# A retention layer with a ternary feed-forward on one core: the first tile's k and q are made apart, loads are issued in another order, one small product and one residual sum change place

## The chip, the cores and the metric

The kernel runs on 1 core of one Trainium2 chip. The metric is device time in microseconds (us) of one execution, lower is better. In the trace, PE is TensorE (PEld its weight loads), DVE is VectorE, ACT is ScalarE, POOL is GpSimd and SP is SyncE; SPq and ACTq are the queues on which SP and ACT issue transfers (DMAs).

## What is computed

x is 4 sequences of 512 tokens with 128 channels, all float32. The reference, cut to what matters:

```python
q, k, v = (proj(Wq), proj(Wk), proj(Wv))            # 16 heads of 8
q, k = _apply_rope(q, cos, sin), _apply_rope(k, cos, sin)
qk = jnp.einsum('bhtd,bhsd->bhts', q, k) * (1.0 / np.sqrt(DH)) * decay[None]
out = group_norm(jnp.einsum('bhts,bhsd->bhtd', qk, v))   # per head
x = _layernorm(x + out @ Wo.T)
h = _bitlinear(x, w_fc) + gate * (x @ v.T @ fast_b.T @ u.T)   # ternary weights plus a rank 16 product
r = jnp.maximum(h, 0.0)
x = _layernorm(x + _bitlinear(r * r, w_proj))
```

## The kernel before

The 2048 tokens are 16 tiles of 128, four to a sequence. Every engine has its program written out by hand in one block, runs it in order, and meets the others only at counted semaphores. After a start-up part, each engine's program goes through 16 slots: slot s makes the running sums of tile s, and in the same slot later stages of tiles s-1, s-2, s-4 and s-5 (group norm, output projection, hidden layer, second projection). Tiles 11 to 15 (called `ta` to `te`) finish in a tail behind the last slot.

The decay is put into the cos and sin tables, so that no mask over token pairs is needed. For each tile PE makes q and k (`project_qkv`, L858) and v (`project_v`, L873); DVE multiplies q and k with the tables (`rotary`, L643 and L645), POOL adds the two products (`rotary_sum`, L325), ACT copies v out of PSUM (`v_out`, L470), and POOL forms all products of k and v per token (`outer`, L340). PE sums them over tokens with a triangle (`running_sums`, L911), DVE multiplies by q (`times_q`, L661) and sums (`sum_d`, L670). The state that is carried from tile to tile is added up by PE (`add_state`) and masked by DVE (`state_out`, L679). For tile 0 DVE makes the first half of the outer product itself (`outer_first`, L710).

Start: the SP queue is given the loads of x, the tables, the feed-forward weights and the token rows, in that order; the ACT queue is given six loads (w_qk, w_v_centre, two parts of the masks, w_on, small) ahead of ACT's first computation. The masks are the triangle (`tri`), `row_centre`, the identity and the head blocks. PE first runs products on zeros (`warm`), then `project_first` (tile 0). In slot 0 PE also makes `out_weights` (L1007, out of w_on and row_centre) and `fast_weights` (L1018, out of small). ACT goes through `norm_factors` (L545), `out_weights_out` (L550), `fast_out` (L559), `weight_sums` (L524, on the feed-forward weights) and then the slots; in slot 1 it also makes the signs (L531) and the spread scales (L539). In slot 2 PE multiplies the state of tile 1 with q of tile 2 (`inter`, L917), which needs ACT's `qT_out` (L409) of that slot; its L932 turns tile 0's normalised output, made by POOL in L355.

Tail: for the tiles 13, 14 and 15 (`tc`, `td`, `te`) DVE makes z, the residual sum behind the feed-forward (`ffn_residual`, L724); ACT squares z and takes the root (`layer_norm_root`, L476 and L479); DVE takes the reciprocal (`layer_norm_rstd`, L701); and the result is scaled and stored, tile 15 last (L764). `relu_squared_last` (L758) is the square of the last hidden tile, in two halves; L1000 and L987 are the second projections.

Of the kernel before, what the change touches and what calls it, by code (L numbers as in the profile page):

```python
# [32 lines left out]
B, T, C = 4, 512, 128  # L33
H = 16
DH = C // H
P = 128
# [6 lines left out]
CV = H * DE  # L43
# [3 lines left out]
N_ROT = 4 * C  # L47
# [31 lines left out]
def build(nc, x_t, x_rows, w_qk, w_v_centre, w_o_norm, w_ffn, small, consts, out):  # L79
# [7 lines left out]
    with ctx:  # L87
# [97 lines left out]
        ld_x = [sem(f"ld_x{b}") for b in range(B)]  # L185
        ld_x_first = sem("ld_x_first")
        ld_rows = [sem(f"ld_rows{b}") for b in range(B)]
# [87 lines left out]
        def _(sp):  # L275
# [38 lines left out]
        def _(pool):  # L314
# [4 lines left out]
            def rotary_sum(t):  # L319
                pool.wait_ge(s_rot, t + 1)  # L320
                if t >= 3:
                    pool.wait_ge(s_prod, 2 * (t - 2))
                    pool.wait_ge(s_qT_ps, later(t - 3))
                    pool.wait_ge(s_state_ps, earlier(t - 3))
                nc.gpsimd.tensor_tensor(out=qk[:, t % 3, :], in0=rot_c[:, t % 2, :], in1=rot_s[:, t % 2, :],  # L325
                                        op=ALU.add).then_inc(s_qk, 1)

            def outer(t):

                h0 = H_FIRST if t == 0 else 0  # L330
                pool.wait_ge(s_qk, t + 1)
# [27 lines left out]
            def layer_norm_2_scale(t):  # L359
# [4 lines left out]
                if t >= 4:  # L364
                    pool.wait_ge(stored[t % 4], 16 * (t // 4))
                nc.gpsimd.tensor_scalar(x2[:, t % 4, :], z[:, t % 4, :], row_1_rstd(t), row_2_rstd(t),
                                        ALU.mult, ALU.mult).then_inc(s_x2, 1)

            rotary_sum(0)
            outer(0)  # L370
            rotary_sum(1)
# [20 lines left out]
        @block.scalar  # L392
        def _(act):
            act.dma_start(wqkvT[:, 0:2 * C], w_qk).then_inc(ld_qk, 16)
            act.dma_start(w_vc_sb[:, :], w_v_centre).then_inc(ld_vc, 16)
            act.dma_start(masks_sb[:, 0:2 * P], consts[:, n_tables:n_tables + 2 * P]).then_inc(ld_tri, 16)
            act.dma_start(masks_sb[:, 2 * P:n_masks], consts[:, n_tables + 2 * P:n_tables + n_masks]).then_inc(ld_masks, 16)
            act.dma_start(w_on_sb[:, :], w_o_norm).then_inc(ld_on, 16)
            act.dma_start(small_sb[:, :], small).then_inc(ld_small, 16)
# [133 lines left out]
            def spread_scales(lo, hi):  # L533

                act.wait_ge(s_limits, 4)
                act.wait_ge(ld_masks, 16)
                act.wait_ge(ld_tri, 16)
                for m in range(lo, hi):
# [24 lines left out]
            out_weights_out()  # L563
            fast_out()
            weight_sums()
            for s, t1, t2, t3, t4 in slots():
# [44 lines left out]
                if t3 is not None and s < NT - 1:  # L611
                    relu_out(t3)
                if s == 1:
                    out_weights_norm_out()
# [19 lines left out]
        def _(dve):  # L634
            def rotary(t):
# [4 lines left out]
                if t < TPB:  # L640
                    dve.wait_ge(ld_tables[t], 16)
                qk_ps = bank_qkv[:, 0:2 * C]
                nc.vector.tensor_tensor(out=rot_c[:, i, :], in0=qk_ps, in1=by_token[:, j, 0:2 * C], op=ALU.mult)  # L643
# [3 lines left out]
                                        in1=by_token[:, j, 2 * C:4 * C].rearrange("p (g a b) -> p g a b", a=2, b=DH // 2),  # L647
                                        op=ALU.mult).then_inc(s_rot, 1)

            def groups(t):  # L650
                return prod[:, t % 2, :].rearrange("p (g d) -> p g d", d=DH + 1)

            def times_q(t, n):

                lo, hi = (0, H_FIRST) if n == 0 else (H_FIRST, H)
                hh = hi - lo
                dve.wait_ge(s_cum, 2 * t + n + 1)
                q_b = heads(qk[:, t % 3, lo * DH:hi * DH]).unsqueeze(2).to_broadcast([P, hh, DE, DH])
                dst = groups(t)[:, lo * DE:hi * DE, 0:DH].rearrange("p (h e) d -> p h e d", h=hh)
# [13 lines left out]
            def state_out(t):  # L673

                n = earlier(t)
                dve.wait_ge(s_state_ps, n)
                if later(t) >= 2:
# [25 lines left out]
            def outer_first():  # L703

                dve.wait_ge(s_qk, 1)
                dve.wait_ge(s_vm, 1)
# [79 lines left out]

            nc.vector.memset(pe_warm[:, :], 0.0).then_inc(s_pe_warm, 1)
            rotary(0)
            outer_first()
# [3 lines left out]
            dve.wait_ge(ld_masks, 16)  # L793
            for s, t1, t2, t3, t4 in slots():
# [56 lines left out]
        def _(pe):  # L851
            def project_qkv(t):
                if t == 2 or (t >= TPB and t % TPB == 0):
                    pe.wait_ge(ld_x[t // TPB], 16)
                pe.wait_ge(s_rot, t)
                if t >= 8:
# [18 lines left out]

            def project_first():
                pe.wait_ge(ld_x_first, 16)
                pe.wait_ge(ld_qk, 16)
                pe.matmul(bank_qkv[:, 0:2 * C], xT[:, 0, :], wqkvT[:, 0:2 * C], start=True, stop=True).then_inc(s_qkv_ps, 1)  # L879
                pe.wait_ge(ld_vc, 16)  # L880
                pe.matmul(bank_y[:, 0:CV], w_v, centred, start=True, stop=True).then_inc(s_wv_ps, 1)
                project_v(0)

            def warm(n, place=bank_h):
# [159 lines left out]
            project_qkv(1)  # L1044
            warm(3)
            pe.wait_ge(ld_tri, 16)
            for s, t1, t2, t3, t4 in slots():
# [95 lines left out]
```

## Time and profile before

| | |
|---|---|
| median of 3 runs | 94.0 us (93.99 to 95.25) |
| the profiled execution | 93.65 us, span 91.9 us |
| granted TensorE clock | 0.99 of full speed |
| busy share | PE 92%, PEld 76%, DVE 77%, ACT 76%, POOL 68% |
| memory read, written | 4.29 MB, 1.05 MB |

A busy share is a mean over the start, the slots and the tail, which have different limits. The chain of waits follows the end back to what released each step. A timeline row gives start, duration, engine, line, operation, operands and, in brackets, the idle time before it with what ended it. A row of a DMA issue gives the size and the time from its issue to its landing.

### The profile page before, as it was taken

The page shows a single profiled execution, that of the slowest core. Times are in us where ns is not written, and L with a number is a line of the kernel's source. Part 1 is how long each engine was busy: PE and PEld are TensorE (multiplying, and loading weights), DVE is VectorE, ACT ScalarE, POOL GpSimd, SP SyncE. Part 2 cuts the span into 40 slices and gives each one's busy share as a digit, 9 for nine tenths or more (in the row PEclk, how much of TensorE's full clock was granted, in tenths as well). Part 3 has the DMA queues.
Part 4 walks back from the last instruction along what each step waited for, and adds up shares of the span by engine and source line. Part 5 has one row for each costly group of instructions (what it writes and reads, how often), then busy time and mean ns, then how long its engine had stood idle before and what let it go on. Part 6 is the DMA issues. An engine that isn't in the chain of part 4 may idle for free.

```text
span 91.9 us, 2179 instructions
## 1 busy us (share of the span) xinstructions
PE 84.2 (92%) x552; PEld 69.4 (76%) x552; DVE 70.5 (77%) x181; ACT 69.6 (76%) x262; POOL 62.2 (68%) x71
## 2 busy tenths in 40 slices
PE   5989999899989999999999999999999999899900
PEld 5847756564859898987979797979895969799800
DVE  0037999999788697989797979798978688845731
ACT  0441689864556789899898989998989897979680
POOL 2039999798589797979989898999895411011130
PEclk9999999999999999999999999999999999999995
DMA  1899995000000000100000001011010101000202
GB/s 35 272 244 384 340 385 206 1 0 0 14 0 0 0 0 0 32 7 29 0 29 4 29 0 36 0 32 29 0 29 0 39 0 29 0 29 7 57 11 74
DMA packets 5083, 5.47 MB, mean 60 GB/s; under 512 B 576, under 2 KB 3520, under 8 KB 5072
## 3 DMA queue, kind: packets, MB, share of 16 engines
q1 hardware_dynamic: 4320, 4.72, 16.0%
q10 hardware_dynamic: 752, 0.62, 2.2%
q8 instruction: 5, 0.08, 0.3%
q14 instruction: 6, 0.05, 0.2%
HBM read 4.29 MB, written 1.05 MB: 58 GB/s over the span
## 4 chain that ended last, share of the span: by engine, by line
PE 32%; POOL 27%; issue 19%; ACT 8%; DVE 6%; DMA 4%; POOLq 1%; ACTq 0%; DVEq 0%
POOL kv L340 15%; POOL qk L325 7%; PE bank_cum L911 7%; DMA w_vc_sb<-in_w_v_centre 4%; POOL og_n L355 4%; PE bank_qkv L858 3%; DVE o_sb L670 2%; PE bank_qkv L1000 2%; PE bank_y L873 2%; PE bank_cum L1000 2%; PE bank_tr L917 2%; ACT squares L476 2%; PE bank_y L948 2%; ACT spread L539 2%; ACT row_sd L479 1%
## 5 line engine op out<-in xcount | busy, mean ns | idle before, releaser
L340 POOL TENSOR_TENSOR kv<-qk,vm 128x896 f32<-128x896 f32 (+1 forms) x16 | 27.5, 1716 | 0.6 <-ACT vm L470 0.2
L661 DVE TENSOR_TENSOR prod<-bank_cum,qk 128x504 f32<-128x504 f32 (+1 forms) x32 | 19.7, 615 | 0.7 <-PE bank_cum L911 0.7
L670 DVE TENSOR_REDUCE o_sb<-prod 128x112 f32<-128x1008 f32 (+1 forms) x16 | 18.6, 1166 | 0.2
L911 PE MATMUL bank_cum<-kv,masks_sb 128*128 128x392 f32 (+1 forms) x42 | 17.6, 515 | 0.0
L325 POOL TENSOR_TENSOR qk<-rot_c,rot_s 128x256 f32<-128x256 f32 x16 | 11.7, 731 | 7.8 <-DVE rot_s L645 7.7
L348 POOL TENSOR_TENSOR kv_lo<-kv,kv_hi 128x504 fp32r<-128x504 f32 x11 | 13.9, 1267 | 2.5 <-ACT kv_hi L424 2.4
L1000 PE MATMUL bank_qkv<-w2T,r 128*128 128x128 f32 x96 | 12.9, 278 | 0.0
L966 PE MATMUL bank_h<-yT,w1T 128*128 128x128 f32 x96 | 12.7, 275 | 0.0
L1000 PEld LDWEIGHTS bank_qkv<-w2T,r 128*128 128x128 f32 x96 | 11.7, 192 | 0.1
L966 PEld LDWEIGHTS bank_h<-yT,w1T 128*128 128x128 f32 x96 | 11.7, 192 | 0.0
L643 DVE TENSOR_TENSOR rot_c<-bank_qkv,tables_sb 128x256 f32<-128x256 f32 x16 | 6.5, 403 | 4.2 <-PE bank_qkv L879 4.1
L911 PEld LDWEIGHTS bank_cum<-kv,masks_sb 128*128 128x128 f32 x42 | 7.5, 189 | 2.7 <-issue 1.9
L355 POOL TENSOR_TENSOR og_n<-o_sb,rstds 128x112 f32<-128x112 f32 x15 | 6.3, 420 | 4.4 <-DVE rstds L696 4.3
L858 PE MATMUL bank_qkv<-wqkvT,xT 128*128 128x256 f32 x30 | 9.1, 384 | 0.0
L724 DVE SCALAR_TENSOR_TENSOR z<-bank_qkv,rstds,y 128x128 f32<-128x128 f32 x11 | 3.9, 350 | 6.3 <-PE bank_qkv L1000 6.3
L873 PEld LDWEIGHTS bank_y<-wqkvT,xT 128*128 128x128 f32 x32 | 5.7, 189 | 2.3 <-issue 0.9
L735 DVE SCALAR_TENSOR_TENSOR y<-bank_y,vm,x_sb 128x128 f32<-128x128 f32 x16 | 5.5, 344 | 2.4 <-PE bank_y L948 2.4
L513 ACT ACTIVATE r<-relu 128x512 f32<-128x512 f32 x11 | 7.0, 635 | 0.0
L499 ACT ACTIVATE relu<-bank_h 128x512 f32<-128x512 f32 x12 | 7.0, 581 | 0.0
L424 ACT ACTIVATE kv_hi<-kv 128x504 fp32r<-128x504 f32 x11 | 6.9, 626 | 0.0
L873 PE MATMUL bank_y<-wqkvT,xT 128*128 128x113 f32 x32 | 6.3, 279 | 0.5 <-ACT wqkvT L516 0.4
L645 DVE TENSOR_TENSOR rot_s<-bank_qkv,tables_sb 128x256 f32<-128x256 f32 x16 | 6.6, 413 | 0.0
(122 smaller groups left out, 193.3 us busy)
## 6 DMA issues: line engine op xcount, KB each, us to landing
tables_sb<-in_consts SPq DMA_DIRECT2D x4, 256.0 KB, 5.6
x_sb<-in_x_rows SPq DMA_DIRECT2D x4, 256.0 KB, 8.6
out_x<-x SPq DMA_DIRECT2D x16, 64.0 KB, 1.5
xT<-in_x_t SPq DMA_DIRECT2D x3, 256.0 KB, 8.6
ffn_in<-in_w_ffn SPq DMA_DIRECT2D x1, 512.0 KB, 7.5
xT<-in_x_t SPq DMA_DIRECT2D x2, 128.0 KB, 4.5
wqkvT<-in_w_qk ACTq DMA_DIRECT2D x1, 128.0 KB, 3.3
masks_sb<-in_consts ACTq DMA_DIRECT2D x1, 128.0 KB, 4.8
```

The lines of the kernel that those rows point to most:

```text
L325: nc.gpsimd.tensor_tensor(out=qk[:, t % 3, :], in0=rot_c[:, t % 2, :], in1=rot_s[:, t % 2, :], op=ALU.add).then_inc(s_qk, 1)
L340: nc.gpsimd.tensor_tensor(out=kv[:, i, h0 * DE * DH:KV].rearrange("p (h e d) -> p h e d", h=H - h0, e=DE), in0=k_b, in1=v_b, op=ALU.mult). ...
L348: nc.gpsimd.tensor_tensor(out=kv_lo[:, t % 2, :], in0=kv[:, t % 3, 0:HALF], in1=kv_hi[:, t % 2, :].bitcast(f32), op=ALU.subtract).then_inc ...
L355: nc.gpsimd.tensor_tensor(out=v_heads(og_n[:, :]), in0=v_heads(o_sb[:, t % TPB, :]), in1=head_rstd(t).unsqueeze(2).to_broadcast([P, H, DE] ...
L499: act.activation(relu[:, t % 2, :], hidden_bank(t)[:, :], ACT.Relu).then_inc(s_relu, 1)
L661: nc.vector.tensor_tensor(out=dst, in0=sums, in1=q_b, op=ALU.mult).then_inc(s_prod, 1)
L670: nc.vector.tensor_reduce(out=o_sb[:, j, :], in_=groups(t)[:, :, 0:DH + (j >= 1)], axis=AX.X, op=ALU.add).then_inc(s_o, 1)
L858: pe.matmul(bank_qkv[:, 0:2 * C], xT[:, t, :], wqkvT[:, 0:2 * C], start=True, stop=True).then_inc(s_qkv_ps, 1)
L873: pe.matmul(bank_y[:, V0:V0 + CV + 1], xT[:, t, :], wqkvT[:, 2 * C:2 * C + CV + 1], start=True, stop=True).then_inc(s_v_ps, 1)
L911: pe.matmul(bank_cum[n][:, 0:KV - HALF if n else HALF], tri, kv[:, t % 3, n * HALF:KV if n else HALF], start=True, stop=True).then_inc(s_c ...
L966: last = pe.matmul(hidden_bank(t)[:, m * P:(m + 1) * P], w1T[:, m * P:(m + 1) * P], yT[:, t % 2, :], start=True, stop=True)
L1000: last = pe.matmul(ffn_place(t), r2[:, t % 2, m * P:(m + 1) * P], w2T[:, m, :], start=(m == 0), stop=(m == MH - 1))
```

## The change

1. The loads change. SP loads x of tile 0 alone, then the k half of the first table, x of tile 1, the q half, and then as before. ACT issues w_v_centre, w_qk and the triangle at the start; w_on, the other masks (now in one load) and small are issued behind `v_out(0)`.
2. k of tile 0 is projected apart into another bank; DVE rotates it and adds the two products itself (`k_first`), then makes its half of the outer product; q of tile 0 follows. PE makes the v weight product first of all. POOL makes its half of the outer product of tile 0 ahead of the sum for q.
3. `fast_weights` and `fast_out` move from slot 0 to slot 1. `out_weights` now waits for `ld_masks` too, as row_centre comes with the later load.
4. z of tile 13 goes ahead of `relu_squared_last` on DVE.
5. Fewer products on zeros: one and one in place of three.

```diff
-            sp.dma_start(xT[:, 0:2, :].rearrange("c t p -> c (t p)"), x_t[:, 0:2 * P]).then_inc(ld_x_first, 16)
-            load_table(0)
+            sp.dma_start(xT[:, 0, :], x_t[:, 0:P]).then_inc(ld_x_first, 16)
...
+            load_table_part(1, ld_table_k)
+            sp.dma_start(xT[:, 1, :], x_t[:, P:2 * P]).then_inc(ld_x_second, 16)
+            load_table_part(0, ld_tables[0])
...
             v_out(0)
+            act.dma_start(w_on_sb[:, :], w_o_norm).then_inc(ld_on, 16)
+            act.dma_start(masks_sb[:, P:n_masks], consts[:, n_tables + P:n_tables + n_masks]).then_inc(ld_masks, 16)
+            act.dma_start(small_sb[:, :], small).then_inc(ld_small, 16)
...
+            def k_first():
+                dve.wait_ge(s_k_first_ps, 1)
+                dve.wait_ge(ld_table_k, 16)
+                rotary_part(bank_state[:, 0:C], C).then_inc(s_k_first_rot, 1)
+                dve.wait_ge(s_k_first_rot, 1)
+                nc.vector.tensor_tensor(out=qk[:, 0, C:2 * C], in0=rot_c[:, 0, C:2 * C], in1=rot_s[:, 0, C:2 * C],
+                                        op=ALU.add).then_inc(s_k_first, 1)
...
             layer_norm_rstd(tb, 1)
+            ffn_residual(tc)
             relu_squared_last()
             layer_norm_rstd(te, 0)
-            ffn_residual(tc)
...
             def out_weights():
                 pe.wait_ge(ld_on, 16)
+                pe.wait_ge(ld_masks, 16)
...
                 if s == 0:
                     out_weights()
+                if s == 1:
                     fast_weights()
-                if s == 1:
                     out_weights_norm()
```

On ACT, at the start of its program, the first rows before:

```order
L394 DMA wqkvT<-in_w_qk 128x256
L395 DMA w_vc_sb<-in_w_v_centre 128x240
L396 DMA masks_sb<-in_consts 128x256
L397 DMA masks_sb<-in_consts 128x240
L398 DMA w_on_sb<-in_w_o_norm 128x130
L399 DMA small_sb<-in_small 16x657
L402 ACT_TABLE_LOAD
L402 ACTIVATE root_warm<-eps_sb 128x1 [waits s_eps]
L516 ACTIVATE wqkvT<-bank_y 128x112 [waits s_wv_ps]
L470 ACTIVATE vm<-bank_y 128x113 [waits s_v_ps] x3
```

and in the changed program:

```order
L406 DMA w_vc_sb<-in_w_v_centre 128x240
L407 DMA wqkvT<-in_w_qk 128x256
L408 DMA masks_sb<-in_consts 128x128
L410 ACT_TABLE_LOAD
L410 ACTIVATE root_warm<-eps_sb 128x1 [waits s_eps]
L524 ACTIVATE wqkvT<-bank_y 128x112 [waits s_wv_ps]
L478 ACTIVATE vm<-bank_y 128x113 [waits s_v_ps]
L526 DMA w_on_sb<-in_w_o_norm 128x130
L527 DMA masks_sb<-in_consts 128x368
L528 DMA small_sb<-in_small 16x657
L478 ACTIVATE vm<-bank_y 128x113 [waits s_v_ps] x2
```

Three issues have moved behind the first copy of v, ahead of the second.

On PE, from the state of tile 0 at the end of slot 0 into slot 1, before:

```order
L923 MATMUL bank_state<-vm,qk 128x112
L1007 MATMUL bank_y<-masks_sb,w_on_sb 128x128 [waits s_vm,ld_on]
L1018 MATMUL bank_h<-small_sb 16x128 [waits ld_small]
L858 MATMUL bank_qkv<-wqkvT,xT 128x256 [waits s_rot]
L873 MATMUL bank_y<-wqkvT,xT 128x113 [waits s_wo_plain,s_vm]
```

and in the changed program:

```order
L961 MATMUL bank_state<-vm,qk 128x112
L1046 MATMUL bank_y<-masks_sb,w_on_sb 128x128 [waits s_vm,ld_masks,ld_on]
L894 MATMUL bank_qkv<-wqkvT,xT 128x256 [waits s_rot]
L909 MATMUL bank_y<-wqkvT,xT 128x113 [waits s_wo_plain,s_vm]
L930 MATMUL bank_tr<-masks_sb,qk 128x128 [waits s_qk]
```

The rank 16 product has left this place, and the product of w_on has a second transfer to wait for; everything of slot 1 is queued behind it.

On DVE, near the end of the tail (`r` is the square of the hidden tile), before:

```order
L701 RECIPROCAL row_rstd<-row_sd 128x1 [waits s_rsd2]
L758 TENSOR_TENSOR r<-relu 128x256 [waits s_ffn_ps,s_relu] x2
L701 RECIPROCAL row_rstd<-row_sd 128x1 [waits s_rsd1]
L724 SCALAR_TENSOR_TENSOR z<-bank_cum,rstds,y 128x128 [waits s_y,s_rstd,s_x2_act,s_ffn_ps]
L724 SCALAR_TENSOR_TENSOR z<-bank_qkv,row_rstd,y 128x128 [waits s_y,s_rrstd1,s_x2,s_ffn_ps]
```

and in the changed program:

```order
L734 RECIPROCAL row_rstd<-row_sd 128x1 [waits s_rsd2]
L757 SCALAR_TENSOR_TENSOR z<-bank_cum,rstds,y 128x128 [waits s_y,s_rstd,s_x2_act,s_ffn_ps]
L791 TENSOR_TENSOR r<-relu 128x256 [waits s_ffn_ps,s_relu] x2
L734 RECIPROCAL row_rstd<-row_sd 128x1 [waits s_rsd1]
L757 SCALAR_TENSOR_TENSOR z<-bank_qkv,row_rstd,y 128x128 [waits s_y,s_rrstd1,s_x2,s_ffn_ps]
```

z of tile 13 (out of bank_cum) stands two squares and a reciprocal earlier.

## Rows read from the trace of the kernel before

**Rows 1.** Chain that ended last, in order of time: start us, us, what.

```profile
1.17 3.92 DMA w_vc_sb<-in_w_v_centre
...
15.56 1.46 ACT spread L539 x5
...
17.38 0.47 PE bank_tr L917 x2
...
32.31 1.76 POOL kv L340
```

**Rows 2.** Timeline, first tile: start us, us, engine line, operation, idle before.

```profile
5.94 0.73 POOL L325 TENSOR_TENSOR qk<-rot_c,rot_s 128x256 f32<-128x256 f32 x1 [4.94 <-DVE rot_s L645]
...
6.47 0.27 ACT L470 ACTIVATE vm<-bank_y 128x113 f32<-128x113 f32 x1 [0.56 <-PE bank_y L873]
...
6.84 0.68 DVE L710 TENSOR_TENSOR kv<-qk,vm 128x504 f32<-128x504 f32 x1 [0.98 <-ACT vm L470]
```

**Rows 3.** Timeline, issues on the ACT and SP queues.

```profile
2.13 0.45 ACTq L397 DMA_DIRECT2D masks_sb<-in_consts  x1
...
3.06 0.43 SPq L290 DMA_DIRECT2D ffn_in<-in_w_ffn  x1
...
3.54 0.55 SPq L283 DMA_DIRECT2D tables_sb<-in_consts  x1
```

**Rows 4.** Page, DMA issues: what, queue, KB, us from issue to landing.

```profile
ffn_in<-in_w_ffn SPq DMA_DIRECT2D x1, 512.0 KB, 7.5
...
wqkvT<-in_w_qk ACTq DMA_DIRECT2D x1, 128.0 KB, 3.3
...
w_vc_sb<-in_w_v_centre ACTq DMA_DIRECT2D x1, 120.0 KB, 3.9
masks_sb<-in_consts ACTq DMA_DIRECT2D x1, 120.0 KB, 6.0
```

**Rows 5.** DMA view, 3.5 to 4.1 us: the fourth table's issue and landing.

```profile
tables_sb<-in_consts SPq DMA_DIRECT2D x1, 256.0 KB, 8.4
```

**Rows 6.** Timeline, end of slot 0 and start of slot 1.

```profile
10.15 0.40 PE L1007 MATMUL bank_y<-masks_sb,w_on_sb 128*128 128x128 f32 x2
...
10.97 0.36 ACT L559 ACTIVATE fbv<-bank_h,small_sb 16x128 f32<-16x128 f32 x1
...
11.23 0.29 ACT L524 ACTIVATE w_magnitude<-ffn_in 128x128 f32<-128x128 f32 x1
...
12.09 0.42 DVE L643 TENSOR_TENSOR rot_c<-bank_qkv,tables_sb 128x256 f32<-128x256 f32 x1
```

**Rows 7.** Timeline, the normalised output of tile 0 and its transpose, slot 2.

```profile
15.82 0.94 POOL L355 TENSOR_TENSOR og_n<-o_sb,rstds 128x112 f32<-128x112 f32 x1
...
16.81 0.32 PE L932 MATMUL bank_io<-masks_sb,og_n 128*112 128x128 f32 x1
```

**Rows 8.** Timeline, end of the tail.

```profile
83.43 1.06 PE L1000 MATMUL bank_cum<-w2T,r 128*128 128x128 f32 x8
...
84.96 0.16 DVE L701 RECIPROCAL row_rstd<-row_sd 128x1 f32<-128x1 f32 x1
...
86.11 1.06 PE L987 MATMUL bank_h<-w2T,r 128*128 128x128 f32 x8
86.12 0.29 ACT L479 ACTIVATE row_sd<-row_sq,eps_sb 128x1 f32<-128x1 f32 x1
...
86.63 0.35 DVE L724 SCALAR_TENSOR_TENSOR z<-bank_cum,rstds,y 128x128 f32<-128x128 f32 x1
...
87.01 0.40 ACT L476 ACTIVATE squares<-z,rstds 128x128 f32<-128x128 f32 x1 [0.59 <-DVE z L724]
...
87.74 0.39 ACT L476 ACTIVATE squares<-z,row_rstd 128x128 f32<-128x128 f32 x1
...
88.05 0.35 DVE L724 SCALAR_TENSOR_TENSOR z<-bank_h,row_rstd,y 128x128 f32<-128x128 f32 x1
...
88.45 0.39 ACT L476 ACTIVATE squares<-z,row_rstd 128x128 f32<-128x128 f32 x1
```

More of the change, by code:

```diff
@@ L185, in build @@
         ld_x = [sem(f"ld_x{b}") for b in range(B)]
-        ld_x_first = sem("ld_x_first")
+        ld_x_first, ld_x_second, ld_table_k = sem("ld_x_first"), sem("ld_x_second"), sem("ld_table_k")
+        s_k_first_ps, s_k_first_rot, s_k_first = sem("s_k_first_ps"), sem("s_k_first_rot"), sem("s_k_first")
         ld_rows = [sem(f"ld_rows{b}") for b in range(B)]
@@ L283, in load_table, with load_table_part @@
                 sp.dma_start(tables_sb[:, piece], consts[:, piece]).then_inc(ld_tables[j], 16)
-            sp.dma_start(xT[:, 0:2, :].rearrange("c t p -> c (t p)"), x_t[:, 0:2 * P]).then_inc(ld_x_first, 16)
-            load_table(0)
+            sp.dma_start(xT[:, 0, :], x_t[:, 0:P]).then_inc(ld_x_first, 16)
+            by_part = lambda ap: ap.rearrange("p (f g c) -> p f g c", f=2, g=2)
+            def load_table_part(part, landed):
+                sp.dma_start(by_part(tables_sb[:, 0:N_ROT])[:, :, part, :],
+                             by_part(consts[:, 0:N_ROT])[:, :, part, :]).then_inc(landed, 16)
+            load_table_part(1, ld_table_k)
+            sp.dma_start(xT[:, 1, :], x_t[:, P:2 * P]).then_inc(ld_x_second, 16)
+            load_table_part(0, ld_tables[0])
             load_table(1)
@@ L324, in rotary_sum @@
                     pool.wait_ge(s_state_ps, earlier(t - 3))
-                nc.gpsimd.tensor_tensor(out=qk[:, t % 3, :], in0=rot_c[:, t % 2, :], in1=rot_s[:, t % 2, :],
+                n = 2 * C if t else C
+                nc.gpsimd.tensor_tensor(out=qk[:, t % 3, 0:n], in0=rot_c[:, t % 2, 0:n], in1=rot_s[:, t % 2, 0:n],
                                         op=ALU.add).then_inc(s_qk, 1)
@@ L330, in outer @@
                 h0 = H_FIRST if t == 0 else 0
-                pool.wait_ge(s_qk, t + 1)
+                if t == 0:
+                    pool.wait_ge(s_k_first, 1)
+                else:
+                    pool.wait_ge(s_qk, t + 1)
                 pool.wait_ge(s_vm, t + 1)
@@ L367, in layer_norm_2_scale @@
                                         ALU.mult, ALU.mult).then_inc(s_x2, 1)
+            outer(0)
             rotary_sum(0)
-            outer(0)
             rotary_sum(1)
@@ L393, in _ @@
         def _(act):
+            act.dma_start(w_vc_sb[:, :], w_v_centre).then_inc(ld_vc, 16)
             act.dma_start(wqkvT[:, 0:2 * C], w_qk).then_inc(ld_qk, 16)
[L395 to L399, printed above, removed]
+            act.dma_start(masks_sb[:, 0:P], consts[:, n_tables:n_tables + P]).then_inc(ld_tri, 16)
             act.wait_ge(s_eps, 1)
@@ L563, in _ @@
             out_weights_out()
-            fast_out()
             weight_sums()
@@ L613, in _ @@
                 if s == 1:
+                    fast_out()
                     out_weights_norm_out()
@@ L641, in rotary @@
                     dve.wait_ge(ld_tables[t], 16)
+                if t == 0:
+                    rotary_part(bank_cum[1][:, 0:C], 0).then_inc(s_rot, 1)
+                    return
                 qk_ps = bank_qkv[:, 0:2 * C]
@@ L648, in rotary, with rotary_part @@
                                         op=ALU.mult).then_inc(s_rot, 1)
+            def rotary_part(ps, lo):
+                pairs = lambda ap: ap.rearrange("p (g a b) -> p g a b", a=2, b=DH // 2)
+                nc.vector.tensor_tensor(out=rot_c[:, 0, lo:lo + C], in0=ps, in1=by_token[:, 0, lo:lo + C], op=ALU.mult)
+                return nc.vector.tensor_tensor(out=pairs(rot_s[:, 0, lo:lo + C]), in0=pairs(ps)[:, :, ::-1, :],
+                                               in1=pairs(by_token[:, 0, 2 * C + lo:3 * C + lo]), op=ALU.mult)
+            def k_first():
[5 more added lines that the diff above has]
+                                        op=ALU.add).then_inc(s_k_first, 1)
             def groups(t):
@@ L657, in times_q @@
                 dve.wait_ge(s_cum, 2 * t + n + 1)
+                if t == 0 and n == 0:
+                    dve.wait_ge(s_qk, 1)
                 q_b = heads(qk[:, t % 3, lo * DH:hi * DH]).unsqueeze(2).to_broadcast([P, hh, DE, DH])
@@ L675, in state_out @@
                 n = earlier(t)
+                if t == 0:
+                    dve.wait_ge(ld_masks, 16)
                 dve.wait_ge(s_state_ps, n)
@@ L703, in outer_first @@
             def outer_first():
-                dve.wait_ge(s_qk, 1)
+                dve.wait_ge(s_k_first, 1)
                 dve.wait_ge(s_vm, 1)
@@ L787, in _ @@
             nc.vector.memset(pe_warm[:, :], 0.0).then_inc(s_pe_warm, 1)
+            k_first()
+            outer_first()
             rotary(0)
-            outer_first()
             rotary(1)
@@ L854, in project_qkv @@
                     pe.wait_ge(ld_x[t // TPB], 16)
-                pe.wait_ge(s_rot, t)
+                if t == 1:
+                    pe.wait_ge(ld_x_second, 16)
+                else:
+                    pe.wait_ge(s_rot, t)
                 if t >= 8:
@@ L876, in project_first @@
             def project_first():
+                pe.wait_ge(ld_vc, 16)
+                pe.matmul(bank_y[:, 0:CV], w_v, centred, start=True, stop=True).then_inc(s_wv_ps, 1)
                 pe.wait_ge(ld_x_first, 16)
                 pe.wait_ge(ld_qk, 16)
-                pe.matmul(bank_qkv[:, 0:2 * C], xT[:, 0, :], wqkvT[:, 0:2 * C], start=True, stop=True).then_inc(s_qkv_ps, 1)
-                pe.wait_ge(ld_vc, 16)
-                pe.matmul(bank_y[:, 0:CV], w_v, centred, start=True, stop=True).then_inc(s_wv_ps, 1)
+                pe.matmul(bank_state[:, 0:C], xT[:, 0, :], wqkvT[:, C:2 * C], start=True, stop=True).then_inc(s_k_first_ps, 1)
                 project_v(0)
+                pe.matmul(bank_cum[1][:, 0:C], xT[:, 0, :], wqkvT[:, 0:C], start=True, stop=True).then_inc(s_qkv_ps, 1)
+                warm(1)
             def warm(n, place=bank_h):
@@ L1044, in _ @@
             project_qkv(1)
-            warm(3)
+            warm(1)
             pe.wait_ge(ld_tri, 16)
```

3 lines of the change are left out of this document (1 added, 2 removed).

## The prediction

> **What bounds the kernel now.** I read the chain of waits in order of time first, to see which stage hands its end to the next. It begins with a transfer, the load of w_v_centre, from 1.17 to 5.09 us; the scales that ACT spreads end a stretch in slot 1 at 15.56 + 1.46 = 17.02; PE goes on with the product of state and q at 17.38; and by 32.31 the chain runs on POOL's outer products [rows 1]. So three stretches matter: the start up to about 17.4 us, the slots, and the tail. The slots' program is the same in both kernels, so I count nothing there: what is gained or lost up to 17.38 is carried through them, and the tail adds its own.
>
> Then I read the timeline of the start. For tile 0 the k side is ready when POOL's sum ends at 5.94 + 0.73 = 6.67, the v side when ACT's copy ends at 6.47 + 0.27 = 6.74; DVE's outer product starts at 6.84 [rows 2]. The two sides come at one time, so the change has to speed up both, which it tries to: w_v_centre goes first on its queue, k is made alone.
>
> Then I looked for who needs whom at the end of slot 0. PE makes the product of w_on and row_centre at 10.15; ACT reaches the copy of the low rank product at 10.97 and the sums of the feed-forward weights at 11.23, and from there it is busy nearly without a break to 17.02; DVE starts the rotation of tile 3 at 12.09 [rows 1, 6]. Last I read the transfers beside it: the feed-forward weights land at 3.06 + 7.5 = 10.56 and the fourth table at 3.54 + 8.4 = 11.94 [rows 3 to 5]. Both are within 0.7 us of the instruction that reads them. The reader is to see that slot 1 can't move forward by much while these two loads stay where they are.
>
> **The start, part by part.** The first product of w_v with its centring: w_v_centre takes w_qk's place as first on the ACT queue. w_qk landed 3.3 us after an issue that must have begun before the next one at 1.17, so about 0.75 + 3.3 = 4.05; w_v_centre landed at 5.09 [rows 1, 4]. From that landing to the end of v's first copy it was 6.74 - 5.09 = 1.65 us [rows 1, 2], so the copy would now end at about 5.7, and at most at 6.2 if w_qk, now second, lands at w_v_centre's old 5.09 and PE stands on k in between. For k no row shows 128 columns of rotation; z is of 128 columns, and takes 0.35 [rows 8]. With two products and a sum that is between half and the whole of POOL's 0.73 and a rotation, so the outer product would start at 5.9 to 6.5, against 6.84: 0.3 to 0.9 us earlier. The smaller items (two more DVE instructions, POOL's order, fewer products on zeros) lie inside this and end before the wait that follows; I cost them at nothing, since PE then stands at the product of w_on. Should that wait not be there, they would cost back what they take of these 0.3 to 0.9.
>
> **The wait that replaces it.** The loads of w_on, the masks and small are now issued by ACT behind the first copy of v, at about 5.7. One issue takes 0.45 [rows 3], so the masks go out at 6.15. PE's product of w_on needs both, as row_centre is in the second. How long do they take? At the near end a load on an empty ACT queue took 3.3 to 3.9 [rows 4], so w_on lands at 9.0 to 9.6, and the masks behind it by 1.0 to 1.5 more: w_v_centre came about 1.05 behind w_qk, and the old second masks, at 2.13 + 6.0 = 8.13, were two loads and 3.04 us behind w_v_centre [rows 1, 3, 4]. That is 10.0 to 11.1. At the far end the load takes 6.0, as the old second masks did, and lands at 12.15. I take 10.55, the middle of the near rows, since the ACT queue is empty when w_on goes out. Before, PE started this product at 10.15, and it waited for nothing there.
>
> What is behind it: PE's whole slot 1, and on ACT the copy of the product, then the sums of the weights. ACT came from the product's start to the next item, at 10.97, in 0.82 [rows 6]. So the sums start at 10.55 + 0.04 + 0.82 = 11.4 instead of 11.23. The low rank copy no longer stands before them, but in slot 1 behind them and ahead of the signs: it takes 11.23 - 10.97 = 0.26 of ACT's time wherever it stands [rows 6], and there ACT has no gap to hide it. So ACT's end at 17.02 moves by 11.4 - 11.23 + 0.26 = 0.43 us, later. Written for any landing M of the masks: the shift is M - 10.12. Moving the copy helps only where ACT could start the sums earlier; the feed-forward weights' 10.56 allows 0.67 less 0.05 for that at the best, if SP's two more issues do not move them.
>
> **The fourth table.** SP issues two more loads ahead of it. Neighbouring issues are 3.54 - 3.06 = 0.48 apart [rows 3]. The far end is that each pushes the landing by a whole issue, 0.96, the near end nothing, as the bytes ahead are the same. I take the middle, 0.45: the split loads move short runs, which cannot be quicker, while the queue is backed up anyway (8.4 us for the fourth table against 3.3 for the first load). DVE then rotates tile 3 at about 12.5 in place of 12.09 [rows 6], and everything of slot 1 on DVE follows: the normalised output of tile 0 and PE's transpose of it at 16.81. That one ends at 17.13 and PE goes on at 17.38, so 0.25 is covered [rows 1, 7]. The table's 0.45 would give 0.2, less than ACT's 0.43, and the two lie side by side. The start thus costs 0.43.
>
> **The tail.** z of tile 13 needs PE's product, ready at 83.43 + 1.06 = 84.49. DVE is free at 84.96 + 0.16 = 85.12, but makes this z at 86.63, behind the squares and a reciprocal; ACT, which had ended the root of tile 15 at 86.12 + 0.29 = 86.41, stands until it squares z at 87.01, and then tile 14 at 87.74 and tile 15 at 88.45 [rows 8]. In the new order the z is there at 85.5, and the square can start at 86.41: 0.60 earlier. ACT's instructions overlap a little at their seams, so it may be up to 0.69. Does the rest follow? Tile 14's z takes the free place at 86.63 and ends at 86.98, before its square at about 87.1. Tile 15's z came 1.04 behind tile 13's square, so at 87.45, and its product ends at 86.11 + 1.06 = 87.17. Nothing else stands in the way. The squares' first half may be pushed by up to 0.1, which PE's own queue hides, as it reaches the product of the second half no earlier. I take 0.65 gained; if z is held up by the hidden tile the bounds are 0.5 and 0.7.
>
> **The sum.** 93.65 + 0.43 - 0.65 = 93.43 us, against the profiled execution's own 93.65 (span 91.9). The median of the runs shown is 94.0, that is 0.35 above it, so a median would be 93.8. I forecast 93.6, between the two.
>
> **The rivals.**
> First, the start pays: the masks land at 9.8, before PE comes for them. PE then is held by its own order only; the shift M - 10.12 is -0.32, and the total is 93.65 - 0.32 - 0.65 = 92.7, or 93.0 by the median. For it: the near rows reach down to 10.0. Against it: the feed-forward weights and the table, which leave little room below. Chance 0.2.
>
> Second, slower: the masks take as long as the old second masks, and land at 12.15. The shift is 2.03 and the time 93.65 + 2.03 - 0.65 = 95.0, or 95.4 by the median. It decides against the change from a landing of 10.12 + 0.65 = 10.77 on, which is only 0.2 above what I take. For it: SP's queue still has its large loads under way then. Against it: the 6.0 was counted on a queue with three loads ahead. Chance 0.17.
>
> The Trainium skill's page "DMA: Bandwidth & Descriptors", section "Queues, rings and completion order", says that each DMA engine goes round between the rings that have work. By that rule the late loads of ACT do not stand behind all that SP has issued, so the second rival would need something else. The trace agrees so far: the old second masks landed at 8.13 although the feed-forward weights of the other queue were out until 10.56 [rows 3, 4].
>
> Third, the table decides: it lands 0.96 later, DVE's chain shifts by 0.96 - 0.25 = 0.7, and that is all that the tail gives: 93.65 + 0.7 - 0.65 = 93.7, no change. For it: more and shorter runs ahead of it on the same queue. Against it: the ACT queue is empty for some microseconds in which SP has the engines to itself. Chance 0.15.
>
> **How the numbers follow.** The forecast has 0.48, the rivals 0.2, 0.17 and 0.15. The range reaches from the first rival to just below the end of the second: 92.6 to 94.9. Within 2% (about what a measurement of this kernel can tell from no change) is 92.1 to 95.9. Faster than that needs a start gain above 1.2 us, which the landing of the feed-forward weights forbids unless the loads speed up as a whole: 0.05. Slower needs the masks beyond 12.7 us (a shift of 2.55): 0.05. The rest is 0.9.
>
> **What would show it.** Right: in the changed trace PE stands ahead of the product of w_on, the wait named after the masks' load; the sums of the feed-forward weights start at 11.3 or later; the product of state and q in slot 2 starts at 17.5 to 18.0; and from tile 13's square to the end ACT has no gap. Wrong: if that product starts below 17.2, the masks came early and the first rival holds; if DVE waits for the fourth table while ACT stands idle, the third; and if tile 15's square is not at least 0.5 us nearer to the end of its hidden product, the tail's term was wrong.

## The result and the profile after

| | before | after |
|---|---|---|
| executions | 94.0, 93.99, 95.25, 93.77 us | 97.64, 97.45, 99.05, 99.17 us |
| median | 94.0 us | 98.34 us |
| the profiled execution | 93.65 us, span 91.9 us | 97.64 us, span 95.8 us |
| granted TensorE clock | 0.99 | 0.982 |

The change makes the kernel slower: the ratio is 1.0387, with a 95% interval of 1.0345 to 1.0428. The times of both kernels lie in two groups some 1.5 us apart, and the ratios, here and below, compare the lower groups.

The first tile did come earlier. Timeline of DVE and POOL, the two halves of the outer product of tile 0:

```profile
6.12 0.68 DVE L743 TENSOR_TENSOR kv<-qk,vm 128x504 f32<-128x504 f32 x1
...
6.18 1.35 POOL L352 TENSOR_TENSOR kv<-qk,vm 128x392 f32<-128x392 f32 x1 [5.17 <-DVE qk L676]
```

DVE's half started at 6.84 before [rows 2], so 0.72 us are gained there. Then the late loads. Timeline of ACT and its queue:

```profile
5.68 0.27 ACT L478 ACTIVATE vm<-bank_y 128x113 f32<-128x113 f32 x1 [1.00 <-PE bank_y L909]
5.68 0.34 ACTq L526 DMA_DIRECT2D w_on_sb<-in_w_o_norm  x1
6.05 0.73 ACTq L527 DMA_DIRECT2D masks_sb<-in_consts  x1
...
11.69 0.39 ACT L556 ACTIVATE centred_norm<-w_vc_sb,w_on_sb 128x112 f32<-128x112 f32 x1 [2.18 <-DMA w_on_sb<-in_w_o_norm]
...
14.09 0.30 ACT L535 ACTIVATE w_magnitude<-ffn_in 128x128 f32<-128x128 f32 x1
```

And how long these loads took, from the DMA view (KB, us from issue to landing):

```profile
masks_sb<-in_consts ACTq DMA_DIRECT2D x1, 184.0 KB, 7.3
...
w_on_sb<-in_w_o_norm ACTq DMA_DIRECT2D x1, 65.0 KB, 5.9
```

The masks land at 6.05 + 7.3 = 13.35. PE needs them. Timeline of PE:

```profile
9.72 0.37 PE L961 MATMUL bank_state<-vm,qk 128*128 128x112 f32 x2
13.42 0.46 PE L1046 MATMUL bank_y<-masks_sb,w_on_sb 128*128 128x128 f32 x2 [3.33 <-issue]
...
15.09 2.77 PE L949 MATMUL bank_cum<-kv,masks_sb 128*128 128x504 f32 x4
```

The product of w_on starts at 13.42, against 10.15 [rows 6], behind 3.33 us in which PE stands. The trace names "issue" there; that it is the masks is seen on DVE, whose `state_out` waited for the same load by name. Timeline of DVE:

```profile
13.35 0.27 DVE L712 TENSOR_TENSOR state<-bank_state,masks_sb 128x112 f32<-128x112 f32 x1 [1.75 <-DMA masks_sb<-in_consts]
```

After the stand the four running sums take 2.77 us, against 1.67 in the kernel before. The table of stretches (us, busy time of PE, PEld, DVE, ACT and POOL with instructions, then PEclk, the granted clock, the DMA engines' share and GB/s) says why:

```profile
10.00:13.00 3.00, 0.09 (x1) 0.00 (x0) 1.57 (x2) 0.48 (x2) 2.92 (x3) 1.00 1.04 340
13.00:14.00 1.00, 0.58 (x4) 0.52 (x4) 0.27 (x1) 0.08 (x1) 0.18 (x1) 0.94 1.06 373
14.00:17.00 3.00, 3.00 (x8) 1.68 (x7) 0.76 (x2) 2.34 (x14) 1.44 (x2) 0.50 0.53 196
17.00:18.00 1.00, 1.00 (x5) 0.60 (x5) 0.97 (x3) 0.00 (x0) 1.00 (x1) 0.85 0.00 0
```

PE did almost nothing for three microseconds and was then granted 0.50 of its clock, 1.2 GHz in place of 2.4, for about three more. In the kernel before all four stretches were granted 1.00. The chain of waits in order of time shows how this goes on:

```profile
5.68 5.92 DMA w_on_sb<-in_w_o_norm
11.60 1.82 issue
...
15.29 2.56 PE bank_cum L949 x4
...
20.36 1.34 ACT spread L550 x5
...
22.18 0.47 PE bank_tr L955 x2
```

The product of state and q starts at 22.18, against 17.38 [rows 1]: 4.80 us later. From there on nothing more is lost. The tail, from PE's and ACT's timelines:

```profile
88.04 1.06 PE L1038 MATMUL bank_cum<-w2T,r 128*128 128x128 f32 x8
```

```profile
90.73 0.29 ACT L487 ACTIVATE row_sd<-row_sq,eps_sb 128x1 f32<-128x1 f32 x1
90.93 0.39 ACT L484 ACTIVATE squares<-z,rstds 128x128 f32<-128x128 f32 x1
...
92.36 0.39 ACT L484 ACTIVATE squares<-z,row_rstd 128x128 f32<-128x128 f32 x1
```

The second projection is 4.61 later than before (83.43) and so is the root (86.12), but the last square only 92.36 - 88.45 = 3.91 [rows 8]. ACT has no gap any more between the root and tile 13's square: 4.61 - 3.91 = 0.70 us are gained. The 3.91 is also the difference of the spans: 95.8 - 91.9 = 3.9.

### The profile page after: what moved, and what is told of

It is laid out like the page before. It is cut to its first block, busy times and chain, and to the rows that moved or that the text cites. A ratio compares the mean times of both kernels' runs of the same rounds, so it can differ in the third digit from the quotient of the medians.

```text
span 95.8 us, 2186 instructions
## 1 busy us (share of the span) xinstructions
PE 85.7 (90%) x552; PEld 71.4 (75%) x552; DVE 71.1 (74%) x184; ACT 69.7 (73%) x262; POOL 61.3 (64%) x71
## 3 DMA queue, kind: packets, MB, share of 16 engines
HBM read 4.29 MB, written 1.05 MB: 56 GB/s over the span
## 4 chain that ended last, share of the span: by engine, by line
PE 32%; POOL 25%; issue 20%; ACT 7%; DMA 6%; DVE 5%; POOLq 1%; DVEq 0%; ACTq 0%
POOL kv L352 15%; POOL qk L334 7%; DMA w_on_sb<-in_w_o_norm 6%; PE bank_cum L949 6%; POOL og_n L367 3%; PE bank_h L924 3%; DVE o_sb L701 2%; PE bank_qkv L1038 2%; PE bank_cum L1038 2%; PE bank_qkv L894 2%; PE bank_y L986 2%; PE bank_y L909 2%; ACT squares L484 2%; PE bank_tr L955 1%; ACT spread L550 1%
## 5 line engine op out<-in xcount | busy, mean ns | idle before, releaser
L949 PE MATMUL bank_cum<-kv,masks_sb 128*128 128x392 f32 (+1 forms) x42 | 18.7, 543 | 0.0
L334 POOL TENSOR_TENSOR qk<-rot_c,rot_s 128x256 f32<-128x256 f32 (+1 forms) x16 | 11.4, 713 | 5.4 <-DVE rot_s L659 5.4
L1004 PE MATMUL bank_h<-yT,w1T 128*128 128x128 f32 x96 | 12.7, 275 | 0.0
L949 PEld LDWEIGHTS bank_cum<-kv,masks_sb 128*128 128x128 f32 x42 | 8.0, 203 | 3.3 <-issue 2.4
L367 POOL TENSOR_TENSOR og_n<-o_sb,rstds 128x112 f32<-128x112 f32 x15 | 5.7, 378 | 6.4 <-DVE rstds L729 6.2
L894 PE MATMUL bank_qkv<-wqkvT,xT 128*128 128x256 f32 x30 | 9.6, 405 | 0.0
L909 PEld LDWEIGHTS bank_y<-wqkvT,xT 128*128 128x128 f32 x32 | 6.4, 211 | 2.0 <-issue 1.3
L478 ACT ACTIVATE vm<-bank_y 128x113 f32<-128x113 f32 x16 | 4.2, 261 | 4.0 <-PE bank_y L909 4.0
```

Of the source, the lines that this page charges most:

```text
L334: nc.gpsimd.tensor_tensor(out=qk[:, t % 3, 0:n], in0=rot_c[:, t % 2, 0:n], in1=rot_s[:, t % 2, 0:n], op=ALU.add).then_inc(s_qk, 1)
L367: nc.gpsimd.tensor_tensor(out=v_heads(og_n[:, :]), in0=v_heads(o_sb[:, t % TPB, :]), in1=head_rstd(t).unsqueeze(2).to_broadcast([P, H, DE] ...
L894: pe.matmul(bank_qkv[:, 0:2 * C], xT[:, t, :], wqkvT[:, 0:2 * C], start=True, stop=True).then_inc(s_qkv_ps, 1)
L909: pe.matmul(bank_y[:, V0:V0 + CV + 1], xT[:, t, :], wqkvT[:, 2 * C:2 * C + CV + 1], start=True, stop=True).then_inc(s_v_ps, 1)
L949: pe.matmul(bank_cum[n][:, 0:KV - HALF if n else HALF], tri, kv[:, t % 3, n * HALF:KV if n else HALF], start=True, stop=True).then_inc(s_c ...
L1004: last = pe.matmul(hidden_bank(t)[:, m * P:(m + 1) * P], w1T[:, m * P:(m + 1) * P], yT[:, t % 2, :], start=True, stop=True)
```

## The experiments

Theory: the late issue of w_on and the masks makes the loss, by a stand of PE and by the clock behind it. Rivals: the split first table and x push the later loads; the low rank product in slot 1 costs; or the stand only shows a slowness that comes from elsewhere.

**The three loads at the start again** (the rest of the change kept).

```diff
             act.dma_start(masks_sb[:, 0:P], ...).then_inc(ld_tri, 16)
+            act.dma_start(w_on_sb[:, :], w_o_norm).then_inc(ld_on, 16)
+            act.dma_start(masks_sb[:, P:n_masks], ...).then_inc(ld_masks, 16)
+            act.dma_start(small_sb[:, :], small).then_inc(ld_small, 16)
...
             v_out(0)
-            (the same three)
```

> The changed kernel, but w_on, the rest of the masks and small are issued at the start again, right behind the triangle. Theory (late issue: the two DMA queues are served together in the order of issue, so a load issued at 6.05 us lands behind all that was issued before it): masks issued near 2.6 land at 7 to 8 us instead of 13.35, TensorE does not stand at the product of w_on (3.3 us before), its clock stays at the upper level, the feed-forward weights land some 0.8 us later, slot 2's product of state and q starts at 17.0 to 17.6 in place of 22.18, and the time is 92.6 to 93.6 us. Rival (the split of k and q, its extra VectorE work and the split loads cost the time): the product of state and q stays above 20 us and the time above 96 us.

Measured: 94.01 us (93.33 to 94.64), ratio 1.0028 [0.9975, 1.008]. PE makes the product of w_on at 11.61 without a stand, and the clock stays at 1.00. So the loss goes with the late issue. But the tail's 0.7 is in this kernel too, so 0.7 is missing, and in the profiled execution (94.49 us) the product of state and q came at 18.92, not at the 17.0 to 17.6 expected. There ACT's table load stands behind the three issues and ends at 4.9 in place of 3.4, and PE's early products took long (last section); what each of the two costs was not tried apart.

**The tail alone**, on the kernel before.

```diff
             layer_norm_rstd(tb, 1)
+            ffn_residual(tc)
             relu_squared_last()
             layer_norm_rstd(te, 0)
-            ffn_residual(tc)
```

> The kernel before with one edit: z of tile 13 ahead of the last square. Theory: ScalarE squares it 0.6 to 0.7 us earlier and the end follows, 93.3 us (ratio 0.992 to 0.994). Rival: the last hidden tile's square is delayed by as much and the end stays, ratio 0.999 to 1.001.

Measured: 93.18 us, ratio 0.9918 [0.9891, 0.9946], that is -0.77 us. The profile has the three last squares one behind the other, at 86.64, 87.35 and 88.06, as in the changed kernel. The term of the tail holds by itself.

**Products in the wait.** The changed kernel, with 11 products on zeros, which the trace counts as 22, in front of the product of w_on (the counts below are the trace's). They compute nothing that is used.

```diff
                 if s == 0:
+                    warm(11)
                     out_weights()
```

> The changed kernel with 11 products on zeros (some 3 us) put on TensorE ahead of its wait for w_on and the masks. Theory: the masks still land near 13.35, but the granted clock stays at its upper level behind the wait; the four running sums of slot 1 take 1.7 us in place of 2.77 and the time falls by 1.0 to 1.5 us against the changed kernel. Rival (the late landing alone costs all 4.8 us, the clock nothing): the same time as the changed kernel, or longer by what the products add.

Measured: 96.32 us, ratio 1.0246 [1.0179, 1.0314]. The loads are as late as before, but the clock was granted at 1.00 throughout. PE's timeline:

```profile
9.84 2.63 PE L924 MATMUL bank_h<-pe_warm 128*128 128x128 f32 x22
13.79 0.46 PE L1046 MATMUL bank_y<-masks_sb,w_on_sb 128*128 128x128 f32 x2 [1.31 <-issue]
...
15.10 1.67 PE L949 MATMUL bank_cum<-kv,masks_sb 128*128 128x504 f32 x4
```

The product of w_on even comes 0.37 later than in the changed kernel, yet the product of state and q comes at 21.16, 1.02 earlier. From the one to the other it takes 7.37 us, against 22.18 - 13.42 = 8.76 at the lower clock. So the clock is worth 1.4 us of the loss, and the wait itself the larger part.

**w_on and the masks behind ACT's table load.** The changed kernel, the two issues moved up, small left late.

```diff
             act.activation(root_warm[:, :], eps_sb[:, :], ACT.Sqrt).then_inc(s_warm, 1)
+            act.dma_start(w_on_sb[:, :], w_o_norm).then_inc(ld_on, 16)
+            act.dma_start(masks_sb[:, P:n_masks], ...).then_inc(ld_masks, 16)
...
             v_out(0)
-            (the same two)
```

> The changed kernel, but w_on and the rest of the masks are issued behind ScalarE's table load, near 3.7 and 4.1 us, in the middle of SP's issues; small stays late. Theory (order of issue): w_on lands near 9.1 and the masks near 9.8, just behind the third table and ahead of the feed-forward weights, which land 0.5 us later than in the changed kernel; no stand of TensorE over 0.5 us; 92.6 to 93.4 us. Rival (a load on the otherwise empty ACT queue is simply slow, 6 to 7 us whenever it is issued): masks near 11, a stand of about 1 us, 94 to 95 us.

Measured: 93.44 us, ratio 0.9953 [0.9922, 0.9983]. The issues go out while ACT is still loading its table, earlier than expected, and the loads take 4.1 and 5.1 us, so they land at 6.3 and 7.7. The product of w_on starts at 10.50 with no stand. The masks are the same load of 184 KB as in the changed kernel, so its size is not what made it take 7.3 there. ACT's timeline, and behind it the chain of waits:

```profile
2.16 1.28 ACT L410 ACT_TABLE_LOAD   x1 [2.16 <-issue]
2.23 0.38 ACTq L411 DMA_DIRECT2D w_on_sb<-in_w_o_norm  x1
2.64 0.47 ACTq L412 DMA_DIRECT2D masks_sb<-in_consts  x1
```

```profile
3.13 5.70 DMA xT<-in_x_t
8.88 0.70 PE bank_qkv L894 x2
```

All of the loss is gone with the place of two issues. But the product of state and q is at 17.94, no earlier than in the tail alone (17.70): now x of tiles 2 and 3 lands at 8.83, and PE stands 1.17 for it. The early k buys nothing here, because the next loads end the same stretch.

**The late loads alone**, on the kernel before (w_on, the masks and small behind the first copy of v, and the waits for the masks with them).

```diff
-            act.dma_start(masks_sb[:, 0:2 * P], ...).then_inc(ld_tri, 16)
-            act.dma_start(masks_sb[:, 2 * P:n_masks], ...).then_inc(ld_masks, 16)
-            (w_on, small)
+            act.dma_start(masks_sb[:, 0:P], ...).then_inc(ld_tri, 16)
...
             v_out(0)
+            (w_on, masks from P on, small)
```

> The kernel before with one part of the change: w_on, the masks behind the triangle and small are issued behind the first copy of v, and the product of w_on waits for the masks. Theory (served in the order of issue): the masks go out near 7.2 us and land near 14.5, TensorE stands some 4 us at the product, its clock falls behind it, and the time is 98 to 100 us, at least as slow as the changed kernel. Rival (another part of the change, k and q apart or the split loads, costs most of it): 94 to 96 us.

Measured: 99.5 us, ratio 1.056 [1.05, 1.0621], so this part alone costs more than the whole change. The chain of waits, and PE's timeline:

```profile
7.38 5.78 DMA w_on_sb<-in_w_o_norm
```

```profile
14.73 0.46 PE L1009 MATMUL bank_y<-masks_sb,w_on_sb 128*128 128x128 f32 x2 [2.54 <-issue]
```

Without the earlier v the loads go out 1.70 later than in the changed kernel, and take as long (5.78 and 6.9). So the early start in the changed kernel hides part of its own loss. Some of this kernel's price is not the loads': in its profile the early products also took long.

**The token rows held back.** The changed kernel; SP waits for the masks before it issues the first token rows, and with them all that comes behind.

```diff
+            sp.wait_ge(ld_masks, 16)
             load_rows(0)
```

> The changed kernel, but SP issues the first token rows and all loads behind them only when the masks have landed, so that less was issued ahead of the late loads (first rows, 5.1 us, and x of the second sequence, 5.8 us, 256 KB each, went out ahead of the masks). Theory (order of issue, whichever queue): masks land 1.2 to 1.6 us earlier, near 11.9, and w_on near 10.9; the time falls by 1.3 to 2.5 us against the changed kernel. Rival (ACT's queue gets its turn only when SP's queue runs out, or is slow by itself): landings as before, 11.6 and 13.35, or beyond the fourth table's 10.9 by the same distance, and the same time.

Measured: 96.06 us (94.84 to 97.29), ratio 1.013 [1.008, 1.0179]; the profiled execution is one of the longer ones, 96.78. Its chain of waits:

```profile
5.60 5.90 DMA masks_sb<-in_consts
11.88 5.34 DMA xT<-in_x_t
17.27 0.87 PE bank_qkv L895 x2
```

The masks take 5.90 in place of 7.3. Two loads of 256 KB, the token rows of SP at 5.11 and x of the second sequence at 5.82, are no longer issued ahead of them; 0.52 MB at the 369 GB/s of the changed kernel's last stretch (11.60 to 13.35) are 1.4 us. But w_on, ahead of which only the token rows had gone out, took 5.90 here and 5.92 there: it gained nothing. In the changed kernel it had landed before those rows (5.11 + 7.0 = 12.1), and the masks before that x (5.82 + 7.8 = 13.6). DMA view of the changed kernel:

```profile
x_sb<-in_x_rows SPq DMA_DIRECT2D x1, 256.0 KB, 7.0
xT<-in_x_t SPq DMA_DIRECT2D x1, 256.0 KB, 7.8
```

So a load on ACT's queue does wait for much of what SP's queue was given before it, but not strictly in the order of issue. In the profiled execution more than half of the gain is lost again: x of the second sequence arrives late, PE stands 1.48 us for it, the clock behind that stand falls to 0.61 (17 to 20 us), and the product of state and q, at 21.42, is only 0.76 earlier than in the changed kernel. The two shorter executions, 95.35 and 94.84, lie 2.1 to 2.8 us below the changed kernel's 97.45 and 97.64, but were not the profiled ones.

**The tail and the low rank product**, on the kernel before: `fast_weights` and `fast_out` in slot 1.

```diff
             out_weights_out()
-            fast_out()
...
                 if s == 1:
+                    fast_out()
...
-                    fast_weights()
                 if s == 1:
+                    fast_weights()
```

> The kernel before with z of tile 13 moved and the low rank product and its copy moved to slot 1, nothing else. Theory (as predicted): ScalarE has no gap for the copy in slot 1, so the product of state and q in slot 2 comes 0.1 to 0.3 us later than in the run with the tail alone, 93.3 to 93.5 us against its 93.18. Rival: TensorE's slot 0 is shorter by the product's 0.32 us, and the time falls to 92.8 to 93.1.

Measured: 94.98 us (94.87 to 95.22), ratio 1.0121 [1.0092, 1.015], some 1.8 us above the tail alone. That was not expected. But from the product of w_on to that of state and q it takes 7.31 us, against 7.22 in the tail alone, so the move itself costs 0.1. The rest lies ahead of it: the six products on zeros took 1.51 us here and 0.84 in the tail alone. So the same kernel was run once more.

> The run of the tail and the low rank product once more, unchanged. There the products ahead of 10 us took twice as long as in the tail alone (the six products on zeros 1.51 us against 0.84 us, the first running sums 1.36 against 1.01), at a recorded clock of 1.00. If that belongs to the one set of runs, it comes out near the tail alone plus 0.1 to 0.3 us, 93.2 to 93.6 us, with six products on zeros in 0.84 us. If it belongs to the program, 94.8 to 95.3 us again, with 1.5 us.

Measured in ten executions: two at 93.2 and 93.32, eight from 94.46 to 95.33. In the profiled one, of 93.2, the six products took 0.85. So the 1.8 us don't belong to the edit: without them it is 93.2 against 93.1 us, the middle of the six shorter executions of the tail alone (its other two took 94.5 and 94.58).

**Middle loads, low rank product back in slot 0.** As with w_on and the masks behind the table load; small goes on SP's queue ahead of the feed-forward weights, and the low rank product stays where it was before.

> The run with w_on and the masks behind the table load, with the low rank product and copy back in slot 0 and small issued on SP ahead of the feed-forward weights (so it lands in their place). k and q stay apart. Theory: what the split of k and q wins at 6 us is lost to x of tiles 2 and 3 and the tables, which land later, so 93.2 to 93.6 us, no better than the tail alone (93.18). Rival: the low rank product in slot 1 was what held that run back, and this one reaches 92.6 to 93.0, below both kernels.

Measured: 93.23 us, ratio 0.992 [0.9886, 0.9954], the same as the tail alone. k and v are together at 6.10, but DVE waits 0.95 for the second table and PE 1.02 behind it.

**More products at the start**, on the tail with the low rank product in slot 1:

```diff
-            warm(6)
+            warm(9)
```

> The tail and the low rank product, with 18 products on zeros in place of 12 at the start, which fill TensorE's gap ahead of the first projection (0.26 us) and some 0.4 us past it. If the slow products ahead of 10 us come from that gap, the first running sums take 1.01 us and the time is 93.4 to 93.9 us. If they do not hang on it, it stays at 95.0 to 95.6 us, the 0.4 us added or hidden.

Measured: ten executions from 92.94 to 93.77, median 93.25, ratio 0.9942 [0.9915, 0.9969]. Without the edit eight of ten took 94.46 or more. The same for the tail alone, with 16 products:

> The tail alone with 16 products on zeros in place of 12 at the start. If products that bridge the gap ahead of the first projection keep TensorE at full rate from there, all runs lie together at 92.9 to 93.5 us, and none at 94.5 us, where two of eight runs of the tail alone lay. If the longer runs have another cause, two or more of the ten lie over 94.4 us.

Measured: ten executions from 92.81 to 93.59, median 93.33, ratio 0.9963 [0.9939, 0.9986]. Last the middle loads with the low rank product in slot 0, and 14 products:

> The changed kernel with the loads of w_o and the masks behind ScalarE's table load, the low rank product in slot 0 and 14 products on zeros in place of 12 at the start. If the split of k and q gains anything once TensorE is at full rate, 92.6 to 93.0 us, below the tail alone with more products; if tile 1's table and the x of tiles 2 and 3 take it back, 93.0 to 93.4 us, the same as that kernel.

Measured: ten executions from 92.95 to 93.61, median 93.14, ratio 0.9933 [0.9909, 0.9957]. x of tiles 2 and 3 again lands at 8.88 and ends PE's wait. This version takes some 0.7% less than the kernel before and the tail alone with more products some 0.4% less; the two can't be told apart, and the split of k and q is not seen to gain anything.

## Why the prediction was wrong, point by point

**The step that failed** is the landing of the late loads: "I take 10.55, the middle of the near rows, since the ACT queue is empty when w_on goes out." The masks landed at 13.35, beyond even the far end of 12.15. The near rows, 3.3 to 3.9 us, were those of loads issued at 0.73 and 1.17, when little was out on either queue; the far end was a load issued at 2.13. At 6.05 the ACT queue is empty too, but SP had issued 2.36 MB by then. The kernel before already showed that the time from issue to landing grows with what is out on both queues: 6.0 us for the masks issued at 2.13, 7.5 and 8.4 for SP's loads at 3.06 and 3.54 [rows 3 to 5], and for w_on itself, issued at 2.62, more than the far end. DMA view of the kernel before:

```profile
w_on_sb<-in_w_o_norm ACTq DMA_DIRECT2D x1, 65.0 KB, 6.9
```

In the changed kernel the issues of both queues up to and including w_on make 2.48 MB, and those up to and including the masks 2.93 MB (the sizes added up). When the two landed, the trace had moved 242 GB/s x 11.6 us = 2.81 MB and 258 GB/s x 13.35 us = 3.44 MB. So the landing goes with the bytes issued ahead on both queues, and comes later still: 2.93 MB had moved at about 12.0 us (246 GB/s x 12.0 us = 2.95 MB). The other 1.35 us of the masks' landing are not explained here; some bytes issued behind them had moved by then. Holding back 0.52 MB of SP's shortened the masks' load by as much as such a sum says, and w_on's not at all.

The Trainium skill's page "DMA: Bandwidth & Descriptors", section "Queues, rings and completion order", was set against the second rival, since engines that go round between rings would let a short load on a free ring pass. Here w_on with 65 KB passed only the token rows that SP had issued 0.57 us before it; it took 5.92 us and landed at 11.60, behind the fourth table, which SP had issued at 4.63 and which landed at 10.93. The measurement decides. The row that I said agreed with the page, the old second masks landing before the feed-forward weights, only shows that they were issued first, at 2.13 against 3.06.

**The issue** itself was right: 5.7 and 6.15 forecast, 5.68 and 6.05 in the trace.

**The shift.** Written for any landing, it was M - 10.12, so 3.23 for 13.35. It came to 4.80. The stand gives 13.42 - 10.15 = 3.27; the way from the product of w_on to that of state and q grew from 7.23 to 8.76. Of these 1.53 the products in the wait take back 1.39, the clock; I had priced the wait at its length alone, so this is a second term that was put at nothing. The remaining 0.14 goes with the low rank product: forecast 0.26, and 0.1 in the run of the tail with it (7.31 against 7.22). Sum for the whole span: 3.27 + 1.39 + 0.14, less 0.19 that the slots regain up to the tail (4.80 to 4.61), less 0.70, makes 3.9.

**The second rival** had the mechanism and the sign, but at 95.0 us not the size. It was given 0.17 and the verdict slower 0.05, for a landing beyond 12.7; it landed 0.65 us beyond that.

**The first tile** came 0.72 earlier, inside the 0.3 to 0.9. That it is worth nothing was right for the reason given, PE's stand at the product of w_on. Where the stand is gone it is still worth nothing that shows, since tile 1's table or x of tiles 2 and 3 then ends the stretch; that second cover I had not named.

**The fourth table** had the wrong sign: forecast 0.45 later, it landed at 4.63 + 6.3 = 10.93, 1.0 earlier than the 11.94 of before. Before, ACT had issued w_on, the second masks and small ahead of it; now they go out behind it, and it takes 6.3 us in place of 8.4. It did not decide anything in the changed kernel: DVE's rotation of tile 3 waited for PE.

**The tail** was right: 0.65 forecast, 0.70 in the profile, 0.77 in the run of its own.

## What to carry to other kernels

A load that is moved later has to be priced by what is still out ahead of it on every queue; an empty queue of its own didn't make it short here. The bytes issued ahead, over the rate at which they move, give a landing that was still 1.35 us too early, so look also at how the time from issue to landing grows with the moment of issue. A wait on TensorE costs more than its length if the granted clock falls behind it (3.3 us of stand cost 1.4 us more here), so look up the clock in the stretch after it. And an early gain at one tile is worth what the next loads leave of it: ask which of them ends the stretch once the first wait is gone.

## What was not expected of the hardware

TensorE's products at the start run at one of two rates, while the recorded clock reads 1.00 in both. The tail with the low rank product, the same program twice; PE's timeline of the execution at 94.98 us:

```profile
8.29 1.51 PE L886 MATMUL bank_h<-pe_warm 128*128 128x128 f32 x6
9.59 1.36 PE L911 MATMUL bank_cum<-kv,masks_sb 128*128 128x504 f32 x2
```

and of that at 93.2 us:

```profile
7.28 0.85 PE L886 MATMUL bank_h<-pe_warm 128*128 128x128 f32 x6
7.96 1.01 PE L911 MATMUL bank_cum<-kv,masks_sb 128*128 128x504 f32 x2
```

In the shorter execution the products come to their full rate at about 5 us, in the longer at about 10; in the changed kernel's profiled execution it is between 6 and 7. The product of state and q comes at 17.64 in the shorter and 19.62 in the longer, and that is what makes the 1.8 us between these two executions. How far it parts the times of the other kernels is not shown: the profiled execution with the rows held back was at its full rate by 5 us and still took 96.78.

With more products on zeros at the start, which leave no gap in front of the first projection, the long executions were not seen: with 18 and with 16 of them none of 20 took more than 93.77 us, where twelve of fourteen and two of eight of the same two kernels with 12 took 94.46 or more, and 18 of 40 of the kernel before, taken beside them, 95.09 or more. The third kernel with more products says nothing on this, as its five executions with 12 took 93.31 at most. PE's timeline with 18 products:

```profile
1.05 4.21 PE L886 MATMUL bank_h<-pe_warm 128*128 128x128 f32 x18 [1.05 <-DVE pe_warm L787]
...
8.01 0.85 PE L886 MATMUL bank_h<-pe_warm 128*128 128x128 f32 x6
8.70 1.01 PE L911 MATMUL bank_cum<-kv,masks_sb 128*128 128x504 f32 x2
```

The Trainium skill's page "TensorE: Matmul & The Clock Gate", section "What's actually happening", says that the engine starts at its lower clock and that the moment of the rise differs from run to run. The durations agree that the moment differs (about 5 and about 10 us); the recorded clock, 1.00 in both, doesn't show it. Whether the closed gap or the number of products keeps the long executions away was not tried apart, nor which share of the price of the early loads and of the late loads alone goes to the slow start.
